# Feed-forward rows prepared two batches ahead, in a transformer layer with adaptive normalisation

### Which function is being tuned?

```python
h = layernorm(x) * (1 + ca) + sa            # ca, sa, ga, ...: one row per batch, from c @ wmod
x = x + ga * attention(h)                   # 16 heads, causal, then wo
h = layernorm(x) * (1 + cb) + sb
y = gelu(h @ w1 + b1) @ w2 + b2             # 256 -> 1024 -> 256
x = x + gb * (h + sigmoid(h @ router_w + router_b) * y)
```

### What was edited?

The rows of a feed-forward batch are prepared two batches ahead: DVE issues `variance(b + 2)` and `normed2(b + 2)` in the step of batch b, between its subtractions, and POOL's `modulate` is cut into `scale_rows` and `shift_rows`, with `finish` of a batch ahead of the next `rstd`. The statistics, root, rows, transposes, rounding and subtraction of batch 0 move into the last attention units and their drain. Of the last attention batch, gating and residual move behind the point where engines leave the stage. Buffers that both stages now use are allocated outside the attention's part of SBUF; the rows of `mod_h` and `mod_g` for the first two batches are loaded as attention starts.

```diff
@@ DMA queue
             enter(sp, "sync", 2)
+            for slot in range(2):
+                load_h(slot, slot)
+                load_g(slot, slot)
...
@@ TensorE, end of attention
             turn_probs(B - 1, NP - 1)
+            turn_h(0, 0)
             weigh(B - 1, NG - 1)
             project(B - 1, NG - 1)
             leave(pe, "tensor")
-            enter(pe, "tensor", 3)
...
-            turn_h(0, 0)
             pe.wait_ge(f_w, 1)
             up(0, True)
@@ VectorE, attention
-                    if last and p == NP - 2:
+                    if last and p == 1:
                         variance(0)
+                    if last and p == 3:
                         normed2(0, True)
...
             def variance(b):
+                if isinstance(b, int) and b == B - 1:
+                    dve.wait_ge(gated_free, B + 1)
...
             keep_pt(B - 1, NP - 1)
+            split_h(0)
             split_o(B - 1, NG - 1)
+            leave(dve, "vector")
+            dve.wait_ge(f_hi_w, 2)
+            v.tensor_tensor(w2_lo[:, :], w2_nat, w2_hi[:, :].bitcast(F32), ALU.subtract).then_inc(f_w, 1)
             for t in range(NT):
                 gate(B - 1, t)
-            leave(dve, "vector")
@@ VectorE, feed-forward
                 if not first:
                     mix(b - 1, 1 - slot)
-                if not last:
-                    variance(b + 1)
                 split_act(b, 0)
-                if not last:
-                    normed2(b + 1)
+                if not last_batches(b, 2):
+                    variance(b + 2)
                 split_act(b, 1)
+                if not last_batches(b, 2):
+                    normed2(b + 2)
                 split_act(b, 2)
                 split_act(b, 3)
                 if not last:
                     score(b + 1, 1 - slot)
                     split_h(b + 1)
-            split_h(0)
+            variance(1)
             score(0, 0)
-            dve.wait_ge(f_hi_w, 2)
-            v.tensor_tensor(w2_lo[:, :], w2_nat, w2_hi[:, :].bitcast(F32), ALU.subtract).then_inc(f_w, 1)
+            normed2(1)
             feed(0, 0, first=True)
@@ ScalarE
             keep_pt(B - 1, NP - 1)
+            round_h(0, True)
             round_o(B - 1, NG - 1)
             leave(act, "scalar")
...
-            round_h(0, True)
             router(0, 0)
@@ GpSimd
-            def modulate(b, slot, nth):
+            def scale_rows(b, slot, nth):
                 pool.wait_ge(ld_modh[slot], 16 * nth)
                 pool.wait_ge(f_xhat, b + 1)
                 for t in range(NT):
                     last = g.tensor_tensor(h2_m[:, t * D:t * D + D], h2_n[:, t * D:t * D + D], mod_h[:, slot, 0:D], ALU.mult)
                 last.then_inc(f_scaled, 1)
+            def shift_rows(b, slot):
                 pool.wait_ge(f_scaled, b + 1)
                 if not isinstance(b, int) or b >= 2:
                     pool.wait_ge(f_mixed, b - 1)
...
-                    if last and p == NP - 2:
+                    if last and p == 1:
                         rstd(0)
+                    if last and p == 3:
+                        scale_rows(0, 0, 1)
+                    if last and p == 5:
+                        shift_rows(0, 0)
...
             normalise(B - 1, NP - 1)
-            modulate(0, 0, 1)
+            leave(pool, "gpsimd")
             add_out(B - 1)
-            leave(pool, "gpsimd")
...
-            def feed(i, slot, last=False):
-                b = 2 * i + slot
-                if not last:
-                    rstd(b + 2)
-                    modulate(b + 2, slot, i + 2)
-                finish(b, slot, i)
-            rstd(1)
-            modulate(1, 1, 1)
...
+            def ahead(b, slot, nth):
+                rstd(b)
+                scale_rows(b, slot, nth)
+            def two_steps(i):
+                shift_rows(2 * i + 2, 0)
+                finish(2 * i, 0, i)
+                ahead(2 * i + 3, 1, i + 2)
+                shift_rows(2 * i + 3, 1)
+                finish(2 * i + 1, 1, i)
+                if not isinstance(i, int) or i < B // 2 - 2:
+                    ahead(2 * i + 4, 0, i + 3)
+            ahead(1, 1, 1)
+            shift_rows(1, 1)
+            ahead(2, 0, 2)
+            two_steps(0)
...
+            two_steps(B // 2 - 2)
+            finish(B - 2, 0, B // 2 - 1)
+            finish(B - 1, 1, B // 2 - 1)
```

More of the change, by code:

```diff
@@ L86, in adaln_layer @@
         qn_t0 = sb("qn_t0", [P, B * S])
+        t_ctx = ExitStack()
+        w2_lo = sb("w2_lo", [P, NF * D], F32R, t_ctx)
+        t_ctx.close()
+        qn_t1 = sb("qn_t1", [P, B * S])
+        gate_a = sb("gate_a", [P, D])
+        gated = sb("gated", [P, NT * D])
+        h2_hi = sb("h2_hi", [P, KD * S], F32R)
+        h2_lo = sb("h2_lo", [P, KD * S], F32R)
         wq_hi0 = sb("wq_hi0", [P, NP * 256], F32R)
@@ L109, in adaln_layer @@
         rms_eps = sb("rms_eps", [P, 2 * NT], F32, a_ctx)
-        qn_t1 = sb("qn_t1", [P, B * S], F32, a_ctx)
         key_t = sb("key_t", [P, B * S], F32, a_ctx)
@@ L121, in adaln_layer @@
         wkva_nat = sb("wkva_nat", [P, D], F32, s_ctx)
-        c_nat = sb("c_nat", [B, 4, D], F32, s_ctx)
+        c_nat = h2[0:B, :, :].rearrange("p s (a d) -> p (s a) d", a=2)
         silu = sb("silu", [B, D], F32, s_ctx)
@@ L162, in adaln_layer @@
         key_sw = sb("key_sw", [P, 2 * S], F32, a_ctx)
-        gate_a = sb("gate_a", [P, D], F32, a_ctx)
         query = sb("query", [P, 2, 2 * S], F32, a_ctx)
@@ L175, in adaln_layer @@
         o_lo = sb("o_lo", [P, 2 * S], F32R, a_ctx)
-        gated = sb("gated", [P, NT * D], F32, a_ctx)
         a_ctx.close()
@@ L182, in adaln_layer @@
         w1_hi, w1_lo, w2_hi = wq_hi0, wq_lo0, wq_hl1
-        w2_lo = sb("w2_lo", [P, NF * D], F32R)
-        h2_hi = sb("h2_hi", [P, KD * S], F32R)
-        h2_lo = sb("h2_lo", [P, KD * S], F32R)
         rout_junk = sb("rout_junk", [P, NT, D])
@@ L352, in _, with load_h, load_g @@
             leave(sp, "sync")
+            def load_h(b, slot):
+                sp.dma_start(mod_h[:, slot, :], mod_rows[bass.ds(b, 1), D:3 * D].broadcast_to([P, 2 * D])).then_inc(ld_modh[slot], 16)
+            def load_g(b, slot):
+                sp.dma_start(mod_g[:, slot, :], mod_rows[bass.ds(b, 1), 3 * D:4 * D].broadcast_to([P, D])).then_inc(ld_modg[slot], 16)
             enter(sp, "sync", 2)
+            for slot in range(2):
+                load_h(slot, slot)
+                load_g(slot, slot)
             sp.dma_start(gate_a[:, :], mod_rows[0:1, 0:D].broadcast_to([P, D])).then_inc(gate_loaded, 16)
@@ L366, in _ @@
             sp.dma_start(w2_nat.rearrange("p (k n) -> p k n", k=NF), w2.rearrange("(k p) n -> p k n", p=P)).then_inc(ld_ffn[1], 16)
[L368 to L372, removed]
             def next_h(b, slot):
@@ L385, in store @@
                              f_out[:, slot, :].rearrange("p (t d) -> p t d", d=D)).then_inc(stored[slot], 16)
-            for slot in range(2):
-                load_h(slot, slot)
-                load_g(slot, slot)
             next_h(0, 0)
@@ L636, in attention, with turn_h @@
                         weigh(*group(b, p, 3))
+            def turn_h(b, slot):
+                pe.wait_ge(f_h2, b + 1)
+                for k in range(KD):
+                    for t in range(NT):
+                        last = nc.tensor.transpose(bank[6][:, k * S + t * P:k * S + t * P + P],
+                                                   h2[:, slot, t * D + k * P:t * D + k * P + P], ident[:, :])
+                last.then_inc(f_ht, 1)
             queries(0, 0)
@@ L982, in normed2, with split_h @@
                 last.then_inc(f_xhat, 1)
+            def split_h(b):
+                dve.wait_ge(f_hhi, b + 1)
+                v.tensor_tensor(h2_lo[:, :], bank[6][:, :], h2_hi[:, :].bitcast(F32), ALU.subtract).then_inc(f_hsplit, 1)
             v.memset(q_lo1[KW1:P, :].bitcast(F32), 0.0)
@@ L1016, in score @@
                 last.then_inc(f_rout, 1)
-            def split_h(b):
-                dve.wait_ge(f_hhi, b + 1)
-                v.tensor_tensor(h2_lo[:, :], bank[6][:, :], h2_hi[:, :].bitcast(F32), ALU.subtract).then_inc(f_hsplit, 1)
             def split_act(b, g):
@@ L1058, in feed @@
                     split_h(b + 1)
-            split_h(0)
+            variance(1)
             score(0, 0)
-            dve.wait_ge(f_hi_w, 2)
-            v.tensor_tensor(w2_lo[:, :], w2_nat, w2_hi[:, :].bitcast(F32), ALU.subtract).then_inc(f_w, 1)
+            normed2(1)
             feed(0, 0, first=True)
             feed(1, 1)
-            with dve.Fori(1, B // 2 - 1) as i:
+            with dve.Fori(1, B // 2 - 2) as i:
                 feed(2 * i, 0)
                 feed(2 * i + 1, 1)
+            feed(B - 4, 0)
+            feed(B - 3, 1)
             feed(B - 2, 0)
@@ L1247, in attention, with round_h @@
                         a(hi[:, :], nat, ACT.Copy).then_inc(f_hi_w, 1)
+            def round_h(b, first=False):
+                act.wait_ge(f_ht, b + 1)
+                if not first:
```

(17 more changed lines are left out.)

### What does the profiler show before the change?

How to read it: one execution, slowest core, us unless ns; L and a number is a source line. 1 busy time by engine, 2 the same in 40 slices (tenths; PEclk the granted TensorE clock), 3 DMA queues, 4 the chain that set the end, 5 groups by cost and what they waited for, 6 DMA issues and landing times.

```text
span 975.7 us, 24218 instructions
## 1 busy us (share of the span) xinstructions
PE 906.2 (93%) x6920; PEld 803.7 (82%) x6920; DVE 630.1 (65%) x2746; ACT 624.8 (64%) x2103; POOL 685.4 (70%) x896
## 2 busy tenths in 40 slices
PE   4887969999999999999999999999998898888996
PEld 1555648889898998989989899898996888888996
DVE  2268645676676676776666766666765666666663
ACT  1326856777777776777777777767775544555552
POOL 2016647888888888888888888888886266666664
PEclk9559979999999999999999999999999899999999
DMA  9800000000000000000000000000012011112111
GB/s 280 237 0 2 0 6 1 2 7 5 0 5 5 0 5 5 0 5 2 3 5 0 5 5 0 5 5 0 5 64 73 12 54 46 39 49 54 54 43 39
DMA packets 23534, 27.61 MB, mean 28 GB/s; under 512 B 2016, under 2 KB 20528, under 8 KB 23248
## 3 DMA queue, kind: packets, MB, share of 16 engines
q1 hardware_dynamic: 22656, 26.68, 9.1%
q10 hardware_dynamic: 816, 0.54, 0.2%
q0 software_dynamic: 32, 0.03, 0.1%
HBM read 22.99 MB, written 4.26 MB: 28 GB/s over the span
## 4 chain that ended last, share of the span: by engine, by line
PE 71%; POOL 11%; issue 7%; DVE 5%; SPq 2%; ACT 1%; DMA 1%; POOLq 0%; DVEq 0%; ACTq 0%
PE bank L568 18%; PE bank L594 9%; PE bank L579 8%; PE bank L614 3%; PE bank L609 3%; PE bank L608 3%; PE bank L547 3%; PE bank L548 3%; PE bank L553 3%; PE bank L554 3%; PE bank L549 3%; POOL h_m L1422 3%; POOL f_rstd L1415 2%; PE bank L412 2%; PE bank L414 2%
## 5 line engine op out<-in xcount | busy, mean ns | idle before, releaser
L1410 POOL TENSOR_TENSOR probs<-probs,row_inv 128x256 f32<-128x256 f32 (+1 forms) x256 | 208.7, 837 | 32.2 <-DVE row_inv L904 27.0
L1194 ACT ACTIVATE probs<-scored,row_min 128x128 f32<-128x128 f32 (+1 forms) x512 | 226.4, 445 | 3.3 <-DVE row_min L878 2.1
L1204 ACT ACTIVATE pt<-bank 128x384 f32<-128x384 f32 x128 | 63.0, 492 | 150.3 <-PE bank L579 148.9
L876 DVE CUSTOM_DVE_ANT_0 scored<-bank,mask_pad 128x128 f32<-128x128 f32 x256 | 73.0, 285 | 120.0 <-issue 117.3
L1398 POOL TENSOR_TENSOR query<-pe_rot,pe_cos 64x256 f32<-64x256 f32 x128 | 92.7, 724 | 38.1 <-ACT query L1184 34.3
L568 PE MATMUL bank<-key_t,query 128*128 (+2 forms) x512 | 111.6, 341 | 2.9 <-POOL query L1400 2.9
L1395 POOL TENSOR_TENSOR pe_rot<-pe_rot,rope 128x256 f32<-128x256 f32 x128 | 96.1, 751 | 24.1 <-DVE pe_rot L889 19.8
L579 PE MATMUL bank<-ident,probs 128*128 128x128 f32 x768 | 105.4, 274 | 2.7 <-POOL probs L1410 2.4
L878 DVE CUSTOM_DVE_ANT_0 scored<-bank,mask_pad 128x256 f32<-128x256 f32 x256 | 107.1, 418 | 0.0
L579 PEld LDWEIGHTS bank<-ident,probs 128*128 128x128 f32 x768 | 92.1, 141 | 16.1 <-POOL probs L1410 3.7
L568 PE MATMUL bank<-key_sw,query 128*128 (+2 forms) x512 | 105.3, 329 | 0.0
(11 more groups left out here) (169 smaller groups left out, 2705.0 us busy)
## 6 DMA issues: line engine op xcount, KB each, us to landing
x_sb<-in_L_attn_hidden_states SPq DMA_DIRECT2D x4, 1024.0 KB, 12.5
mod_h<-mod_rows SPq DMA_DIRECT2D x16, 256.0 KB, 3.5
out_x<-f_out SPq DMA_DIRECT2D x16, 256.0 KB, 2.2
key_t<-in_L_attn_wo SPq DMA_DIRECT2D x1, 2048.0 KB, 17.5
gate_a<-mod_rows SPq DMA_DIRECT2D x16, 128.0 KB, 2.9
qn_t<-in_L_ffn_w SPq DMA_DIRECT2D x2, 1024.0 KB, 7.2
mod_g<-mod_rows SPq DMA_DIRECT2D x16, 128.0 KB, 2.9
qn_t<-in_L_wmod SPq DMA_DIRECT2D x1, 1536.0 KB, 9.5
```

What stands on the lines that cost most here:

```text
L876: v.tensor_tensor_reduce(out=o[:, 0:P], in0=s[:, 0:P], in1=mask_pad[:, P:2 * P], scale=-SCALE, scalar=3.0e38, op0=ALU.add, op1=ALU.min, ac ...
L1194: last = a(probs[:, p % 2, j, c], scored[:, p % 2, j, c], ACT.Exp, scale=-1.0, bias=row_min[:, p % 2, n:n + 1], accum_out=row_sum[:, p % 2 ...
L1410: last = g.tensor_tensor(part, part, inv[:, :, t:t + 1].broadcast_to([P, 2, n]), ALU.mult)
```

### How long did it take before?

| what | value |
|---|---|
| time, median of 3 runs | 977.2 us (976.62 to 978.17) |
| the profiled execution's own time | 977.95 us |
| its span | 975.7 us |
| busy share of the span | PE 93%, POOL 70%, DVE 65%, ACT 64% |
| feed-forward, one batch (two mixes start at 840.10 and 866.16 us, two batches apart) | 13.03 us |
| feed-forward, window 840 to 866 us, of 26 us: busy PE, DVE, ACT, POOL | 23.53, 17.80, 13.48, 16.25 us |
| granted TensorE clock there | 1.00 |

### Did it help?

Run time stayed within half a per cent, up by 0.37%.

The changed kernel is slightly slower: 979.61 us median (977.98 to 980.89) against 975.9 us (973.43 to 978.17) for the kernel before, measured in turn on the same chips; the ratio is 1.0037, 95% interval 1.0028 to 1.0047. The profiled execution has a span of 978.9 us against 975.7.

What follows compares the result with a forecast made beforehand. TensorE was taken as closest to its limit, waiting on POOL's rows, with a chain through POOL replacing that wait; -7 us steady batches, -1 last batch but one and -5 transition gave -13, 964 us, range 954 to 975.

Steps and rivals of the forecast that it cites:

- TensorE stood still 1.24 us per batch for the transposes: Feed-forward batch of 13.03 us: TensorE waits 1.24 us for rows from POOL; alone it would allow about 11.8 us.
- the wait for the transposes: Feed-forward steps: preparing rows two batches ahead removes TensorE's 1.24 us wait for the next batch's rows.
- The wait for the root on VectorE: Between batch b's second and third subtraction, VectorE's normalisation of b+2 needs POOL's root, issued after shift and finishing b-1.
- POOL's arm from the end of the mix to the root: POOL in each batch: 2 x 0.84 us shift, 2 x 0.89 and 1.29 finishing, 1.21 root.
- I expect 12.5 us, half of a possible 1.2 us gone: Steady feed-forward batches: period falls from 13.03 to 12.5 us, over 13 batches -7 us.
- The chain: Mix, POOL's shift, finishing and root, then normalised rows, subtraction and last matmuls: 12.6 us, about 13.0 with hand-overs.
- The relief that was counted on: POOL's operations, slowed beside VectorE, get faster as VectorE often idles; the root alone took 0.72 us with nothing beside it.
- The transition: Attention to feed-forward: 2.37 us wait, 1.10 transposes, about 1.4 rounding and subtraction leave; about 5 us POOL work enters; -5 net.
- The last batch but one: Feed-forward's last batch but one has no preparation left: -1 us.
- a way to the other side: POOL chain at contended prices, 13.2 us a batch, attention units losing the transition's gain: 979.5 us; chance of slower 0.06.

### Why was the prediction wrong?

The main cause of the measured time: in the changed kernel VectorE runs a closed loop in every batch, 13.42 us long against 13.03 before, because the normalised rows of batch b+2 stand in its queue ahead of the last two subtractions, the score and the low part of the next batch's rows. They wait for a root that now comes 7.9 us after the start of the mix (4.2 before), and POOL's scaling, which follows them, then runs beside the score. With those rows alone moved to the end of the step, and all else as in the change, the kernel took 958.41 us instead of 979.61, a batch 11.9 us, and TensorE was busy in all of the 26 us of the window read. How the gain splits between the wait, the rows' own time and the slower score was not tried.

Point by point:

- That TensorE stood still 1.24 us per batch for the transposes, and would need about 11.8 us alone, was right in the main: 11.9 us were reached once nothing held it. Its own need rose a little, as the first product of a batch takes 0.3 us longer in every kernel with the changed transition. VectorE's loop holds only the first 12 of that product's 48 matmuls, so by estimate this is under 0.1 of the 0.39 us that a batch lost.
- That the wait for the transposes would go was right. The wait for the root on VectorE, which was to come in its place, is 0.60 us and was 0.60 us before; what is new is that it lies later in the step. POOL's arm from the end of the mix to the root was put at 6.0 us and measured 6.15 (842.30 to 848.45).
- The step that failed is "I expect 12.5 us, half of a possible 1.2 us gone", 7 us in all; twelve steady batches lost 4.7 us instead. The chain was added up to 13.0 us, closed through the last matmuls, and 0.5 us were taken off for a faster POOL. It closes through VectorE: behind the last two subtractions come the score (1.8 us), the tanh and the rounding on ScalarE (VectorE waits 0.85 us for them) and the subtraction of the next rows (0.6 us), and only then the next mix and the next first product. TensorE had ended its batch at 853.24 us; the mix started at 853.92, when VectorE came to it. With the rounding and that subtraction put ahead of tanh and score, the loop does close through the matmuls, at 12.6 us a batch, and the kernel took 969.24 us.
- The relief that was counted on, POOL faster beside an idle VectorE, reached the shift (0.84 to 0.74 us) and the root (1.21 to 1.03), but not the finishing (0.89 to 0.97 and 1.29 to 1.32 us an operation). And the other engine paid: the variance's last operation rose from 0.17 to 1.12 us and the score from 0.69 to 0.91 us an operation.
- POOL's finishing was taken for the whole of the root's lateness. It is one arm of two. The other is VectorE's own: the variance now stands behind the first subtraction, for which VectorE waits 1.73 us. In the trace both arms end together, at 847.27 and 847.29 us, the second because the variance's last operation ran on until POOL's addition ended. The root ahead of the finishing alone took 986.32 us: the root came 1.4 us earlier in the step, but the finishing then slowed VectorE's rows and subtractions by more. The variance ahead of the subtraction alone took 978.39 us, both together 969.06.
- The transition was put at -5 us; in the trace the first mix starts 1.26 us earlier. The idle time and the transposes left the path, as said, and TensorE started the first product 3.9 us earlier. But the first activation came only 1.0 us earlier, since batch 0's score moved behind the low part of w2 (2.3 us), the gating and a variance, and TensorE stood 2.48 us before the second product. With the transition alone the kernel took 972.07 us, 4.0 us below the kernel before, so it did not cause the loss.
- The last batch but one was put at -1 us and gave -0.7.
- The prediction named a way to the other side, 13.2 us a batch and 979.5 us, and that time came. It had put it down to POOL's prices and a slower end of attention; the runs show the order on VectorE. That the figure agrees to 0.1 us is luck.

### What carries over to other kernels?

Preparing data earlier helps only if the engine that prepares it does not stand, in its in-order queue, at a late input with urgent work behind it. Walk the queue of each engine once round the steady step, waits included, up to the same operation of the next step: the loop may close through an engine that is busy only three quarters of the time. And where an operation waits for two arms, removing one may show nothing or worse: here 978.39 and 986.32 us against 979.61, and 969.06 with both removed. Try both together before the theory is dropped.

### What did the runs show of the hardware?

Small VectorE operations took as long as POOL's operation beside them still ran. The variance's last operation, 128x2, took 0.17 us with POOL idle (with the root put ahead of the finishing); in the changed kernel it started at 846.16 us, inside POOL's addition (845.98 to 847.27), and ended at 847.29, 0.02 us after it. With the variance moved ahead as well as the root, the shift's operation did the same: it took 1.25 us and ended at 854.78, 0.02 us after an addition that ended at 854.76. An operation of the score took 0.42 us with POOL idle (with the rows at the end of the step) and 0.95 us beside POOL's scaling. The subtraction `h_lo`, which reads one operand from PSUM, took 0.68 to 0.69 us in every kernel, also beside that addition in the kernel before (from 786.48 us, inside 786.29 to 787.58). The Trainium skill says in "SBUF — State Buffer", section "Who interferes with whom", that VectorE and GpSimd share a port pair that one of them holds for its whole instruction while the other fully blocks, and that a VectorE instruction with at most one SBUF input outside the two-port modes doesn't contend. The rows of the shift, the score and `h_lo` agree with that. The variance's last operation has one SBUF input and was held all the same, which agrees only if it ran in a two-port mode; whether it did, no run here shows.
